# Eight-core two-layer decoder on Trainium2: the front end rebuilt, the context keys moved, the masks as bf16 products

## The chip, the cores and the metric

The kernel runs on all 8 cores of one Trainium2 chip. The batch of 32 sequences of 64 tokens is split, so each core has 4 sequences (256 tokens of 128 features) and reads all the weights for itself, 12 MB in float32. Nothing passes between cores. The metric is the device time of the slowest core in microseconds (us): the median of the runs before is 193.5, from 193.32 to 193.56.

## What is computed

The reference, cut to the calls and to the first block, which the change rebuilds (`_layernorm` has no gain and no shift):

```python
x = x + mamba(_layernorm(x))                    # in_proj, conv, scan over 64 steps, out_proj
x = x + cross_attention_0(_layernorm(x), ctx, mask)   # 16 heads of 64, mask and causal
x = x + experts_0(_layernorm(x))                # 8 experts of 256, two chosen per token
x = x + attention_1(_layernorm(x))              # 16 heads of 8, rotary, causal
x = x + cross_attention_1(_layernorm(x), ctx)   # 16 heads of 8, causal
x = x + experts_1(_layernorm(x))                # 8 experts of 512

def mamba(x):
    u, x_gate = jnp.split(x @ in_proj_w, 2, axis=-1)
    u = jax.nn.silu(conv3(u) + conv_b)
    delta, b, c = jnp.split(u @ x_proj_w, [D_INNER, D_INNER + D_STATE], axis=-1)
    delta = jax.nn.softplus(delta @ dt_proj_w + dt_proj_b)
    a = -jnp.exp(A_log)
    # for each token: h = exp(delta*a)*h + delta*b*u ; y = sum_s h*c
    y = (ys + u * D_param) * jax.nn.silu(x_gate)
    return y @ out_proj_w
```

## The kernel before

A core's 256 tokens are two **streams** of 128 tokens (t = 0 and 1), each a tile of 128 partitions by 128 features. Each engine has its own instruction list. After a straight **front** (lines 681 to 693 on TensorE, 783 to 813 on ScalarE, 853 to 861 on GpSimd, 1086 to 1117 on VectorE) `run` (line 215) interleaves the steps of the two streams by the counts in `TURNS`, a table written by hand: so many steps of stream 0, so many of stream 1, and so on. Each engine issues strictly in that order and waits on semaphores, so a step that waits holds everything behind it on its engine. `WARM` and the constants `WARM_START` (13), `WARM_NORM` (3), `WARM_CONV` (5) put products of zeros on TensorE in places where it would idle; line 410 (`mm`) records nearly every product, so the tiles tell them apart.

**Transfers.** SyncE issues all of them in one queue, in order (line 389 on): x_in, `first` (all constants, w_in, conv weights), `mamba`, ctx, `keys0`, the mask, `attnx`, `attn0`, `moe0`, `attn1`, `moe1`, b_2.

**Front.** VectorE takes the statistics of x (L878 to L880); GpSimd raises the variance to -0.5 (L821), with the exponent in a column of `first`; VectorE normalises (L885), TensorE transposes (L424), ScalarE copies out (L703); `in_proj` makes u and the gate; ScalarE and VectorE make the convolution (L788, L1098, L1099), ScalarE the silu (L791, L794). `x_proj` then gives the raw steps, a copy (L800) takes them to SBUF, `dt_proj` multiplies by w_dt, ScalarE adds the bias (L805), and softplus is a chain of five over both streams at once: L1111 (minus the absolute value), L808 (exp), L810 (ln), L1113, L1114, with L1115 and L1117 behind. The scan of either stream starts after that.

**Scan.** For each stream 8 steps of two states each: `spread` (TensorE) broadcasts rows of b and c into PSUM, L894 multiplies by b (VectorE), L718 makes four decays (ScalarE), L902 is the scan (VectorE), L728 copies c, L840 weighs (GpSimd), `add` sums on TensorE. In stream 0's part lie the keys (`keys0`, L707) and values (`values_c`, L1083) of the context for attention 0, and, after stream 0's last scan, `context` (L905): keys and values of the context for cross attention 1 and the mask tile for attention 0, all on VectorE for both streams at once.

**Attention.** Attention 0: L958 adds the mask tile to the scores, L961 takes the maximum, L964 subtracts, L738 is exp, L968 and L969 the sum, L845 the division on GpSimd. Attention 1 and 2: `mask1` (L1000) adds the causal mask on VectorE, `max1` is a maximum on VectorE (L1003) and a subtraction on GpSimd (L850), then exp. The two expert stages follow attention 0 and attention 2: `up` and `down` on TensorE, activations on ScalarE and VectorE, and L1078 adds each expert's share.

## Time and profile before

| | |
|---|---|
| median of the runs | 193.5 us (193.32 to 193.56) |
| the profiled execution | 192.69 us; span of its slowest core (core 4) 190.8 |
| spans of the 8 cores | 187.1 to 190.8 us |
| TensorE matmul busy | 158.8 us, 83% |
| VectorE busy | 124.4 us, 65% |
| ScalarE busy | 74.2 us, 39% |
| GpSimd busy | 43.7 us, 23% |
| transfers | 12.01 MB read, busy until about 43 us |

A span runs from a core's first to its last instruction; the execution's time is 1.9 us longer than the longest span. In the views "idle before" is the time in which an engine waited, and the name behind it is what came last. A product in float32 shows as two instructions. The busy time of TensorE holds the warming products.

### The profile page before, as it was taken

What the parts mean: (1) busy time and instruction counts of PE and PEld (TensorE: products, weight loads), DVE (VectorE), ACT (ScalarE), POOL (GpSimd) and SP (SyncE); (2) the same over time, 40 slices, a digit from 0 to 9 for tenths busy, and PEclk for the clock granted to TensorE, in tenths of its full rate; (3) what the DMA queues carried; (4) which work ended last, traced back from release to release, by engine and by line L of the source; (5) the groups of instructions that cost most, each with busy time, mean ns of one, the idle gap of its engine ahead of it and who ended that gap; (6) DMA issues with size and microseconds to landing.
All of it is one profiled execution on the core that took longest, in us unless ns stands there. A gap on an engine that the chain in (4) does not pass through costs nothing.

```text
span 190.8 us, 3554 instructions; the slowest of 8 cores (187.1 to 190.8 us)
## 1 busy us (share of the span) xinstructions
PE 158.8 (83%) x1382; PEld 123.6 (65%) x1382; DVE 124.4 (65%) x314; ACT 74.2 (39%) x184; POOL 43.7 (23%) x50
## 2 busy tenths in 40 slices
PE   7698847988379976968999997698786789999994
PEld 2257625656258854736999996355444478998994
DVE  3133369999999795474479999975362574774453
ACT  2156699852566701362414321022325155253310
POOL 3200005643067544305010010231414130100000
PEclk9979975799957999999999999969999999999999
DMA  5999999950000000000000000000000000000000
GB/s 97 302 278 268 293 342 377 323 244 0 0 0 3 0 0 0 3 3 0 3 0 0 5 0 2 0 3 0 0 3 0 0 5 0 0 5 0 0 3 28
DMA packets 1905, 12.37 MB, mean 65 GB/s; under 512 B 344, under 2 KB 864, under 8 KB 1376
## 3 DMA queue, kind: packets, MB, share of 16 engines
q1 hardware_dynamic: 1888, 12.14, 20.4%
q8 instruction: 11, 0.18, 0.4%
q14 instruction: 6, 0.05, 0.1%
HBM read 12.01 MB, written 0.13 MB: 64 GB/s over the span
## 4 chain that ended last, share of the span: by engine, by line
PE 48%; DVE 11%; issue 8%; POOL 6%; ACT 4%; POOLq 0%; DVEq 0%
PE ps L410 45%; DVE scores L1000 2%; POOL scores L850 2%; POOL swept L840 2%; PE ps L562 2%; ACT probsT L742 2%; DVE row_max L1003 1%; ACT scores L738 1%; PE ps L424 1%; POOL scores L845 1%; DVE xn L885 1%; POOL rstd L821 1%; DVE scores L964 1%; DVE scores L958 1%; DVE row_sum L968 1%
## 5 line engine op out<-in xcount | busy, mean ns | idle before, releaser
L410 PE MATMUL ps<-xT,pack_moe 128*128 128x128 f32 x256 | 33.2, 277 | 0.0
L410 PEld LDWEIGHTS ps<-xT,pack_moe 128*128 128x128 f32 x256 | 30.6, 192 | 0.5 <-issue 0.5
L410 PE MATMUL ps<-warm 128*128 128x512 bf16 x92 | 28.4, 434 | 1.2 <-DVE warm L1086 1.2
L840 POOL TENSOR_TENSOR swept<-swept,c_copy 128x512 f32<-128x512 f32 x16 | 20.3, 1272 | 34.0 <-DVE swept L902 33.1
L410 PE MATMUL ps<-pack_moe,swept 128*128 128x128 f32 x192 | 26.4, 280 | 1.3 <-DVE x_res L1078 1.2
L410 PEld LDWEIGHTS ps<-pack_moe,swept 128*128 128x128 f32 x192 | 23.4, 192 | 2.3 <-issue 2.0
L718 ACT ACTIVATE decay<-late,pack_mamba 128x128 f32<-128x128 f32 x64 | 19.9, 392 | 3.8 <-DVE swept L902 3.8
L902 DVE TENSOR_TENSOR_SCAN swept<-decay,ps 128x512 f32<-128x512 f32 x16 | 19.5, 1220 | 2.6 <-ACT decay L718 1.3
L821 POOL TENSOR_TENSOR rstd<-var_eps,pack_first 128x1 f32<-128x1 f32 x12 | 6.6, 551 | 61.7 <-DVE var_eps L880 57.5
L410 PE MATMUL ps<-swept,pack_first 128*128 128x256 f32 x64 | 19.6, 456 | 0.7 <-POOL swept L840 0.7
L703 ACT COPY xT<-ps 128x128 f32<-128x128 f32 x12 | 3.2, 267 | 36.2 <-PE ps L424 36.2
L410 PEld LDWEIGHTS ps<-swept,pack_first 128*128 128x128 f32 x64 | 13.6, 225 | 4.6 <-POOL swept L840 2.2
L410 PEld LDWEIGHTS ps<-warm 128*128 128x128 bf16 x92 | 9.6, 112 | 10.5 <-issue 5.8
L1078 DVE SCALAR_TENSOR_TENSOR x_res<-ps,gate,x_res 128x128 f32<-128x128 f32 x32 | 10.9, 347 | 8.1 <-PE ps L410 7.2
L774 ACT ACTIVATE swept<-ps,pack_moe 128x128 f32<-128x128 f32 x32 | 9.0, 371 | 10.0 <-PE ps L410 10.0
L894 DVE TENSOR_TENSOR ps<-late,ps 128x512 f32<-128x512 f32 x16 | 11.1, 692 | 1.5 <-PE ps L410 1.0
L742 ACT COPY probsT<-ps 128x1024 f32<-128x1024 f32 x6 | 6.1, 1011 | 13.0 <-PE ps L562 13.0
L410 PE MATMUL ps<-bc_split,sel 96*128 96x128 bf16 x64 | 6.6, 265 | 5.2 <-DVE ps L894 3.7
L850 POOL TENSOR_TENSOR scores<-scores,row_max 128x1024 f32<-128x1024 f32 x4 | 7.6, 1902 | 14.1 <-DVE row_max L1003 14.1
L769 ACT ACTIVATE gated<-ps 128x256 f32<-128x256 f32 x16 | 6.0, 384 | 11.3 <-PE ps L410 11.3
L410 PEld LDWEIGHTS ps<-bc_split,sel 96*128 96x128 bf16 x64 | 5.5, 122 | 7.5 <-DVE ps L894 4.6
L1060 DVE TENSOR_SCALAR swept<-ps,pack_moe 128x128 f32<-128x128 f32 x32 | 8.9, 342 | 0.0
(147 smaller groups left out, 231.5 us busy)
## 6 DMA issues: line engine op xcount, KB each, us to landing
pack_moe<-in_moe SPq DMA_DIRECT2D x1, 4120.0 KB, 36.6
pack_moe<-in_moe SPq DMA_DIRECT2D x1, 3076.0 KB, 25.2
pack_attn<-in_attn SPq DMA_DIRECT2D x1, 1088.0 KB, 16.0
pack_keys<-in_keys SPq DMA_DIRECT2D x1, 1024.0 KB, 10.8
pack_mamba<-in_mamba SPq DMA_DIRECT2D x1, 754.0 KB, 7.4
pack_attn<-in_attn SPq DMA_DIRECT2D x1, 514.0 KB, 25.8
pack_first<-in_first SPq DMA_DIRECT2D x1, 475.0 KB, 5.6
pack_attnx<-in_attnx SPq DMA_DIRECT2D x1, 385.0 KB, 12.3
```

Of the source, the lines that this page charges most:

```text
L410: return pe.matmul(out_ap, lhsT, rhs, start=start, stop=stop)
L718: ins = act.activation(decay[:, s % RING, i, c, :], delta[:, c, cols(t)], ACT.Exp, scale=a_neg[:, c, n:n + 1])
L742: act.copy(probsT[:, t].rearrange("p h q -> p (h q)"), banks(t, probs_bank(k))).then_inc(pT_ready[t], 1)
L769: act.activation(gated[:, t, e % RING, :], at(t, e % RING, C0 * P), ACT.Tanh, scale=0.5).then_inc(tanh_done[t], 1)
L774: ins = act.activation(hidden[:, t, e % RING, c, :], at(t, bank_slot(m, e) % RING)[:, c * P:(c + 1) * P], ACT.Relu, bias=b_1[:, e, c:c + 1])
L821: pool.tensor_tensor(rstd[:, t:t + 1], var_eps[:, t:t + 1], kc[:, K_HALF + t:K_HALF + t + 1], ALU.pow).then_inc(rstd_ready[t], 1)
L840: pool.tensor_tensor(weighed[:, s % RING], state[:, s % RING], c_rows, ALU.mult).then_inc(hc_done[t], 1)
L850: pool.tensor_tensor(v, v, row_max[:, t, :].unsqueeze(2).to_broadcast([P, HEADS, S]), ALU.subtract).then_inc(shifted[t], 1)
L894: dve.tensor_tensor(at(t, 2).rearrange("p (i c t) -> p i c t", i=PAIR, c=NC), du[:, :, cols(t)].unsqueeze(1).to_broadcast([P, PAIR, NC, P] ...
L902: dve.tensor_tensor_scan(state[:, s % RING].rearrange("p i c t -> p (i c t)"), decay[:, s % RING].rearrange("p i c t -> p (i c t)"), at(t, 2),
L1060: ins = dve.tensor_scalar(hidden[:, t, e % RING, c, :], at(t, bank_slot(m, e) % RING)[:, c * P:(c + 1) * P], b_1[:, e, c:c + 1], 0.0, ALU. ...
L1078: dve.scalar_tensor_tensor(x_res[:, t, :], at(t, 3, D), gate[:, t, e:e + 1], x_res[:, t, :], ALU.mult, ALU.add).then_inc(acc_done[t], 1)
```

## The change

It does six things.

1. **Transfers by use.** `first` is split: `lead` (identity, conv weights), then `w_in`, then `mamba`, ctx, `keys0`, `shape` (the other constants and w_out), `attn0`, `attnx`, and the rest. The exponent column is a memset on GpSimd. b_dt (one row) and the mask are issued by ScalarE on its own queue.
2. **Step projections fused.** `fuse_steps` multiplies w_xd by w_dt on TensorE while u is still in the convolution; VectorE copies the product (`w_step`); the steps are then one product with u, with the bias as a product of one row. `x_proj`, `dt_proj`, L800 and L805 are gone.
3. **Softplus per stream.** A new step `steps` for each stream: absolute value, exp, ln on ScalarE from PSUM, the split of b and c and the rest on VectorE. Stream 1's comes after stream 0's last scan. Three tables of ScalarE are loaded by hand, at the start, after the silu, and after the last decay.
4. **Context later.** Keys and values for cross attention 1 are made per stream, behind `out0`: the bias on ScalarE, the widening of the keys on GpSimd, the values on VectorE.
5. **Masks as bf16 products.** A product of an identity (or a repeated diagonal) with the mask, in bf16, opens each accumulation of scores; L958 and L1000 are gone, the maximum and the subtraction read PSUM, and the subtraction of `max1` is on VectorE instead of GpSimd.
6. **Orders.** `TURNS` is rewritten for all engines; `WARM_START` goes from 13 to 9, `WARM_CONV` from 5 to 0.

```diff
-WARM_START, WARM_NORM, WARM_CONV, WARM_DT = 13, 3, 5, 0
+WARM_START, WARM_NORM, WARM_CONV = 9, 3, 0
...
-            load("first")
+            load("lead")
+            load("w_in")
             load("mamba")
             sp.dma_start(ctx_in[:], a["ctx"]).then_inc(ctx_loaded, 16)
             load("keys0")
-            sp.dma_start(mask_in[:], a["mask"].partition_broadcast(P)).then_inc(mask_loaded, 16)
+            load("shape")
+            load("attn0")
             load("attnx")
-            load("attn0")
...
+            def fuse_steps():
+                pe.wait_ge(loaded["mamba"], 16)
+                for m in range(NC):
+                    for c in range(NC):
+                        ins = mm(ps[:, 7, m * DI:(m + 1) * DI], w_xd[:, c, m * P:(m + 1) * P], w_dt[:, c, :], c == 0, c == NC - 1)
+                ins.then_inc(inproj_done, 1)
+
+            def steps_of(t):
+                if t == 0:
+                    pe.wait_ge(ones_set, ROW)
+                    pe.wait_ge(small_loaded, 32)
+                    pe.wait_ge(wstep_ready, 1)
+                    pe.wait_ge(u_ready, NC)
+                z = ps[:, (3, 7)[t], 0:NC * P]
+                for m in range(NC):
+                    mm(z[:, m * P:(m + 1) * P], b_dt[:, m * P:(m + 1) * P], ones_row, True, False)
+                    for c in range(NC):
+                        ins = mm(z[:, m * P:(m + 1) * P], w_step[:, c, m * P:(m + 1) * P], u_act[:, c, cols(t)], False, c == NC - 1)
...
             def scores0(t):
...
+                for u in range(2):
+                    mm(at(t, u), ident16[:], bias0[:, cols(t)].unsqueeze(1).to_broadcast([P, HP // 2, P]), stop=False)
...
             def scores1(t, k):
...
+                later = turn16[:, P + (k - 1) * S:P + k * S].unsqueeze(1).to_broadcast([P, HQ, S])
+                for quad in range(NQ):
+                    mm(at(t, quad, HQ * S), turn16[:, 0:P], later, stop=False)
...
         @block.scalar
...
+            def steps_of(t):
+                act.wait_ge(z_done[t], 1)
+                e = dt_e[:, :, cols(t)]
+                act.activation(e, ps[:, (3, 7)[t], 0:NC * P].rearrange("p (c t) -> p c t", c=NC), ACT.Abs).then_inc(soft_step[t], 1)
+                act.wait_ge(soft_step[t], 1)
+                act.activation(e, e, ACT.Exp, scale=-1.0).then_inc(soft_step[t], 1)
+                act.wait_ge(soft_step[t], 2)
+                act.activation(e, e, ACT.Ln, bias=1.0).then_inc(soft_step[t], 1)
...
+            act.preload_act_table_set("silu_and_others")
+            act.dma_start(b_dt, a["b_dt"]).then_inc(small_loaded, 16)
+            act.dma_start(mask_in[:], a["mask"].partition_broadcast(P)).then_inc(small_loaded, 16)
...
         @block.gpsimd
...
-            def max1(t, k):
-                pool.wait_ge(max_ready[t], k)
-                v = scores[:, t, :].rearrange("p (r j) -> p r j", j=S)
-                pool.tensor_tensor(v, v, row_max[:, t, :].unsqueeze(2).to_broadcast([P, HEADS, S]), ALU.subtract).then_inc(shifted[t], 1)
+            def context(t, k):
+                if k == 0:
+                    pool.wait_ge(loaded["shape"], 16)
+                    pool.wait_ge(kx_lin[t], 1)
...
+                    pool.tensor_tensor(Kx[1][:, 2 * t:2 * t + 2], keys, heads, ALU.mult).then_inc(kx_wide[t], 1)
...
         @block.vector
...
+            dve.wait_ge(loaded["lead"], 16)
+            dve.tensor_copy(ident16[:], ident)
+            dve.wait_ge(small_loaded, 32)
+            link(dve.tensor_scalar(bias0[:], mask_in[:], -NEG, NEG, ALU.mult, ALU.add))
             for c in range(NC):
+                dve.wait_ge(conv_mid, c + 1)
...
+            dve.wait_ge(inproj_done, 4)
+            dve.tensor_copy(w_step.rearrange("p c t -> p (c t)"), bank(7)).then_inc(wstep_ready, 1)
```

The order in which TensorE's list begins, behind `in_proj`, is now `fuse_steps`, the transposes of ctx, `steps` of stream 0, two `keys0`, `spread 0 0`, two `keys0`, `values_c`. On VectorE it is, after stream 0's last scan: the last `values_c`, `steps` of stream 1, `gate_y 0`, scan 1 0. In attention 0 TensorE has `context 0` between `out0 0` and `probs 1 0`, and `context 1` between `out0 1` and the third `up`.

## Rows read from the trace of the kernel before

**Rows 1.** The page's head and its part 1: busy us, share, instructions.

```profile
span 190.8 us, 3554 instructions; the slowest of 8 cores (187.1 to 190.8 us)
PE 158.8 (83%) x1382; PEld 123.6 (65%) x1382; DVE 124.4 (65%) x314; ACT 74.2 (39%) x184; POOL 43.7 (23%) x50
```

**Rows 2.** Windows by stage: us; busy of PE, PEld, DVE, ACT, POOL; clock; DMA.

```profile
9.40:27.80 18.40, 13.46 (x59) 10.47 (x58) 7.16 (x17) 12.69 (x23) 0.00 (x0) 0.87 1.00 294
27.80:68.20 40.40, 33.88 (x232) 25.13 (x231) 37.46 (x49) 24.82 (x74) 20.00 (x17) 0.81 0.33 118
68.20:90.70 22.50, 16.53 (x208) 11.72 (x206) 13.45 (x22) 6.31 (x9) 7.54 (x6) 1.00 0.01 1
90.70:119.00 28.30, 27.02 (x290) 26.10 (x290) 23.32 (x87) 7.82 (x23) 1.55 (x3) 1.00 0.01 2
119.00:154.00 35.00, 27.80 (x270) 15.25 (x270) 20.67 (x48) 8.50 (x15) 9.19 (x10) 0.95 0.01 1
154.00:190.80 36.80, 33.68 (x311) 32.39 (x310) 20.10 (x84) 12.21 (x40) 2.45 (x2) 1.00 0.02 5
```

**Rows 3.** DMA issues: what, size in KB, us from issue to landing.

```profile
pack_keys<-in_keys SPq DMA_DIRECT2D x1, 1024.0 KB, 10.8
pack_mamba<-in_mamba SPq DMA_DIRECT2D x1, 754.0 KB, 7.4
pack_first<-in_first SPq DMA_DIRECT2D x1, 475.0 KB, 5.6
mask_in<-in_mask SPq DMA_DIRECT2D x1, 32.0 KB, 10.1
```

**Rows 4.** Timeline of the front: start, us, engine, line, operation.

```profile
4.15 0.15 DVE L880 TENSOR_SCALAR var_eps<-mean_var 128x1 f32<-128x1 f32 x1
6.85 1.08 POOL L821 TENSOR_TENSOR rstd<-var_eps,pack_first 128x1 f32<-128x1 f32 x2 [4.20 <-DMA pack_first<-in_first]
9.46 3.30 PE L410 MATMUL ps<-xT,pack_first 128*128 128x256 f32 x8
12.60 0.48 DVE L1098 SCALAR_TENSOR_TENSOR early<-ps,pack_first,early 128x252 f32<-128x252 f32 x1 [4.20 <-ACT early L788]
15.15 2.83 PE L410 MATMUL ps<-u_act,pack_mamba 128*128 128x256 f32 x12 [1.32 <-ACT u_act L794]
22.21 1.28 ACT L810 ACT_TABLE_LOAD   x1
23.51 0.63 ACT L810 ACTIVATE early<-early 128x512 f32<-128x512 f32 x1
25.66 0.07 DVE L1115 MEMSET late<- 128x8 f32 x1
27.82 1.22 DVE L902 TENSOR_TENSOR_SCAN swept<-decay,ps 128x512 f32<-128x512 f32 x1 [1.34 <-ACT decay L718]
```

**Rows 5.** The scans on core 3, whose span is also 190.8 us.

```profile
L902 DVE TENSOR_TENSOR_SCAN swept<-decay,ps x16: 1219/1220/1221, 25.8 to 65.4; 128x512 f32<-128x512 f32 x16
```

**Rows 6.** Timeline between stream 0's last and stream 1's first scan.

```profile
45.61 1.21 DVE L912 TENSOR_SCALAR bias<-mask_in 128x256 f32<-128x256 uint8 x1
47.19 1.22 DVE L927 TENSOR_TENSOR Kx<-kT,pack_first 128x1024 f32<-128x1024 f32 x1
50.78 1.22 DVE L902 TENSOR_TENSOR_SCAN swept<-decay,ps 128x512 f32<-128x512 f32 x1
```

**Rows 7.** Groups by line, then one timeline row: attention's subtractions and mask additions.

```profile
L850 POOL TENSOR_TENSOR scores<-scores,row_max 128x1024 f32<-128x1024 f32 x4 | 7.6, 1902 | 14.1 <-DVE row_max L1003 14.1
L1000 DVE TENSOR_TENSOR scores<-ps,pack_first 128x1024 f32<-128x1024 f32 x4 | 4.9, 1220 | 4.5 <-PE ps L410 4.5
125.16 1.06 DVE L986 TENSOR_TENSOR kT<-late 128x128 f32<-128x128 f32 x1
```

**Rows 8.** Windows of shorter stretches, with the granted clock in the third column from the end.

```profile
9.50:12.40 2.90, 2.90 (x9) 2.33 (x8) 0.00 (x0) 0.93 (x2) 0.00 (x0) 0.52 0.86 273
26.00:34.00 8.00, 6.25 (x20) 4.43 (x21) 6.33 (x8) 7.64 (x24) 3.38 (x3) 0.50 1.02 356
```

331 lines of the change are left out of this document (168 added, 163 removed), and 12 rows, old and new, of the table TURNS.

## The prediction, made before the changed kernel had run

> **What bounds the kernel now.** I read the windows by stage first [rows 2], against part 1 of the page [rows 1]. The two expert stages, 90.7 to 119 and 154 to 190.8, are TensorE's: 27.0 of 28.3 us and 33.7 of 36.8 busy. The scan stage, 27.8 to 68.2, is VectorE's: 37.5 of 40.4. The front up to 27.8 belongs to no engine: 13.5, 7.2, 12.7 and 0 us busy in 18.4; it is a chain of short steps that hand over to each other. Attention 0 and attentions 1 and 2 (119 to 154) are chains too, no engine over 80%. So time can be won in the front one for one, in the scan stage by taking work off VectorE, in the attentions where a link of the chain goes, and none is to be had in the expert stages, where every new product on TensorE costs its full time.
>
> Then the timeline of the front [rows 4] and the transfers [rows 3]. The variance of both streams is ready at 4.3, but GpSimd starts at 6.85, because its exponent column lies in `first`, which lands at 1.17 + 5.6 = 6.8. The in_proj products run from 9.46 to 12.76; the convolution starts at 12.60, the products with u at 15.15, softplus's ln table loads at 22.21, delta is ready at 25.7 and the first scan starts at 27.82, 12.7 us after u.
>
> **The front, step by step.** Core 4's times.
> - Transfers: before w_in is complete 128 + 68 + 256 = 452 KB have to arrive instead of 603. 603 KB had landed at 6.8, x (128 KB) at 2.9, so about 124 KB per us: `lead` about 4.0, w_in 5.6 to 6.0. `mamba` is complete after 1125 KB instead of 1357; that was at 1.65 + 7.4 = 9.05, and the 232 KB less at about 300 KB per us [rows 2] give 8.3. `keys0` was complete at 13.4, now 12.5.
> - Norms: the exponents wait for nothing, so the two powers (0.54 each) follow the variances, at 3.75 and 4.3, and the normalised tiles are ready at 4.7 and 5.25. The 9 warming products at 0.43 end at 5.0. Two transposes, two copies, three warming products: in_proj starts at about 7.0 instead of 9.46, and TensorE has not idled before it.
> - in_proj took 3.30 us for 8 instructions at a granted clock of 0.52 [rows 8]; the same count of instructions at clock 1.00 takes 0.214 each (12 in 2.83 us less the last's drain, [rows 4]), so 1.7. End at 8.7.
> - Convolution: now per half, 8.05 to 10.05, u ready at 10.45 (before 15.0). No table load lies in between.
> - Fused weights: 8 instructions, 8.7 to 10.5 (w_dt is there at 8.3), copy 0.67 on VectorE to 11.35. This, not u, is what the step product waits for: 0.9 us of slack for u.
> - Steps of stream 0: 12 instructions of 128 columns, about 1.45, then b and c 0.45: z at 12.85, b and c at 13.3. ScalarE: absolute value, exp, ln on 256 columns, 0.47 + 0.38 + 0.38 with their handovers, to 14.2. VectorE: the split at half its width (five operations, 1.35) to 14.65, then 0.42 + 0.42 + 0.05: delta at 15.55. Before, from z (19.9) to delta it was 5.8 us; now 2.7: half the width, and one table load (1.28, [rows 4]) less on the chain. The second of the two loads saved lies before the decays and was hidden.
> - TensorE's keys of two heads stand ahead of spread 0 0: 13.35 to 15.25, then spread to 15.85; the copy of keys on ScalarE (0.59) ends at 15.85 and the four decays (1.28) at 17.15. First scan at **17.2 instead of 27.82: 10.6**.
>
> Core 3, with the same span, ran in_proj without the half clock and had its first scan at 25.8 [rows 5]; for it the gain is 8.6. The time is the slowest core's, so I take the middle, **9.6**.
>
> The Trainium skill speaks to the table loads ("ScalarE: Activation LUTs", What ACT_TABLE_LOAD costs): a load of about 1.28 us plus a drain of about 1.38, 2.66 for each switch. The trace has the load at 22.21 to 23.49 and the next activation at 23.51 [rows 4], so the load agrees and no drain stands on this chain. By the page's sum each load taken off the chain would be worth 1.4 us more.
>
> **The scan stage.** VectorE sheds the context work, 0.46 + 1.21 + 0.42 + 1.22 + 0.85 = 4.2 us between 45.2 and 49.2, ahead of stream 1's first scan at 50.78 [rows 6]. The mask conversion and its minimum move to the front, where VectorE waits anyway (5.5 to 8; cover 1.3 us, see the slow rival). What comes in is `steps` of stream 1, 1.35 + 0.95 = 2.3, and a cast of 256 columns (0.4) in mix 0. Stream 1's first decay now waits for its delta, about 0.4 more than before. The fourth copy of values moves behind scan 0 7 and costs the same. 4.2 - 2.3 - 0.4 - 0.4 = **1.1**; one step remains 2.05 us, L894 and L902 back to back. ScalarE's part of `steps 1` hides under scans 5 to 7.
>
> **Attention 0 and experts 0.** Adding the mask goes from VectorE (1.23) and becomes 2 products of 512 bf16 columns, 0.43, behind the wait for the queries: stream 1's chain gains 0.8. It is given back: the context's products (0.65) now stand between out0 0 and probs 1 0, the widening (GpSimd, 512 columns, 1.27 like a weighing) and the addition of values (0.58) ahead of stats 0 2. By my count stream 0's norm comes at 89.85 + shift instead of 89.8, so experts 0 starts at most 0.2 earlier, and in it TensorE, the bound, gets 0.65 for stream 1's context. The norm of stream 1 is 1.1 later, hidden by three steps of experts. Sum **-0.45**. Bounds: -1.5 (the widening late on both) to +0.8 (all of it hidden).
>
> **Attentions 1 and 2.** A link was mask 1.22, maximum 1.22, subtraction on GpSimd 1.90 [rows 7]: 4.4 with handovers. It becomes 0.43 of products, maximum, subtraction on VectorE 1.24 (L964 took 1.22 for it): 2.95. VectorE's load is unchanged, and the addition that took 1.06 instead of 0.29 beside GpSimd's subtraction [rows 7] is free of it, 0.77. Four links, but few count. The stretch between project1 1 and scores1 1 1 is held by 12 warming products to 129.6, and VectorE now does the subtraction of stream 0 ahead of rotate 1: gain 0.5 to 0.9. For the link of attention 2 in stream 0, -0.43 + 2.5, of which ScalarE's exp standing ahead of turn_out 1 1 and the five warming products of out1 1 1 take back most: values1 0 2 comes about 1.0 earlier. norm 0 5 is no longer behind mask1 1 2 (xn at 152.89 with its root at 152.35): 0.5. Sum **1.5**, from 0 to 4. Experts 1: same products, no change.
>
> **Sum.** 9.6 + 1.1 - 0.45 + 1.5 = 11.75. 192.69 - 11.75 = 180.9 for the profiled execution; the median stood 0.8 above it, so **181.7**.
>
> **Rivals.**
> 1. *The clock.* TensorE was granted 0.50, 1.2 instead of 2.4 GHz, in 26 to 34, after standing idle from 23 to 26.6, and in in_proj after 1.7 idle us [rows 8]. If it is granted half in the new front, fusing (+1.7), steps and b, c (+1.5) and keys (+1.9) are on the chain, less 0.9 of slack: +4.2, 186. For: fewer warming products, and transfers that decide the start of fusing. Against: from 1.2 to 15.8 I find no idle stretch over half a microsecond.
> 2. *More from the attentions.* Nothing takes back the shorter links: 2.5 more, and context hidden, 1.2 more: 178. Against: the order of the engines is strict.
> 3. *The transfer of keys* in front of spread 0 0: if it lands later than 13.35, each us is a us; at 16 the time is 184.4. For: keys has 1 MB and three more transfers are in flight. Against: it was complete at 13.4 with 232 KB more ahead of it.
> 4. *Slower: the small transfers.* VectorE now waits for the mask ahead of the convolution, and TensorE for both ahead of the steps. The mask landed at 3.45 + 10.1 = 13.6 [rows 3], in order behind keys0. If ScalarE's queue is served only when SyncE's has nothing pending (about 43), the convolution starts at 44.7 and the first scan is at 43 + 9.5 = 52.5: 217 us. In general the first scan is at landing + 9.5; up to 7.7 it costs nothing, and from 7.7 + 11.75 = 19.5 on the kernel is slower than before. Against: a queue of its own has no keys before it, and 33 KB are 0.1 us of bandwidth; issued at about 2.5 I expect it at 4.5 to 7. The Trainium skill ("DMA: Bandwidth & Descriptors", Queues, rings and completion order) says that an engine takes turns between its queues packet by packet; no row here has two loading queues to show it, and by it the mask would be early and 217 us excluded.
> 5. *The change does not do what it says*: the front is no shorter, since the fused weights wait for `mamba` as x_proj could have. Then only 2.1 us remain: 191.4. Against: x_proj started at 15.15 with `mamba` there since 9.05.
>
> **Chances.** Forecast 0.71, clock 0.12, attentions 0.08, keys 0.04, small transfers 0.04, not as said 0.01. The forecast's own range is 179.5 to 184; with rivals 1, 2 and 3 the range is **177.3 to 187**. A measurement of this kernel tells about 0.2% (0.4 us) from no change. Faster 0.95, same 0.01, slower 0.04.
>
> **What would show it.** First scan near 17 on every core; the mask landing before 8; in_proj at clock 1.00 and starting at 7; fusing from 8.7 to 10.5; VectorE's first L902 of stream 1 about 21.5 after the first of stream 0 (before 23); experts 0 some 0.5 us longer; 33.5 us from 119's counterpart to the first product of experts 1. Wrong would be: a first scan after 20; TensorE at half clock between 7 and 16; idle time of TensorE before a transfer in the front; the widening on GpSimd ahead of a norm that TensorE waits for.

## The result and the profile after

The changed kernel took 183.57, 183.83 and 185.73 us beside 193.5 before; a fourth run in a state in which TensorE is granted a lower clock (196.52) is left out. The ratio to the kernel before is 0.9525 (95% interval 0.9448 to 0.9603), 4.7% faster. The forecast was 181.7 with a range of 177.3 to 187.0: the side and the range held; two of the three runs lie 1.9 and 2.1 us above the forecast, the third 4.0. The profiled execution took 183.57, and its slowest core is core 3.

The page's head and part 1, which answer to [rows 1]:

```profile
span 181.8 us, 3639 instructions; the slowest of 8 cores (178.6 to 181.8 us)
PE 159.1 (88%) x1415; PEld 124.8 (69%) x1415; DVE 120.8 (66%) x323; ACT 71.8 (40%) x184; POOL 37.4 (21%) x50
```

TensorE does as much as before, VectorE 3.6 us less, GpSimd 6.3 less. What went is waiting time.

Windows by stage on core 3, which answer to [rows 2] (us; busy of PE, PEld, DVE, ACT, POOL; clock; DMA):

```profile
7.90:20.76 12.86, 12.07 (x59) 10.07 (x60) 6.44 (x20) 7.88 (x18) 0.00 (x0) 0.87 1.02 337
20.76:60.40 39.64, 34.55 (x228) 25.34 (x227) 35.89 (x52) 26.66 (x77) 19.97 (x17) 0.83 0.49 169
60.40:84.10 23.70, 19.12 (x286) 13.75 (x284) 11.57 (x22) 7.02 (x10) 7.66 (x7) 1.00 0.01 2
84.10:114.50 30.40, 29.27 (x271) 27.04 (x263) 26.29 (x97) 8.01 (x22) 2.59 (x4) 1.00 0.00 1
114.50:145.50 31.00, 25.96 (x269) 14.96 (x262) 16.84 (x38) 8.48 (x15) 3.46 (x7) 1.00 0.01 2
145.50:181.80 36.30, 33.18 (x310) 31.97 (x309) 20.52 (x85) 11.96 (x40) 0.55 (x1) 1.00 0.02 5
```

Four marks in each core's timeline cut the span the same way in every kernel: the first scan, the last scan's start, the first product of experts 0 and that of experts 1. The cores run one program, so the eight of them show how much of a stage is fixed and how much is the clock's. The table gives us for each stretch, before and after. "Slowest" is core 4 before and core 3 after; "undisturbed" is core 6 before and core 0 after, two cores whose TensorE lost little to half clock.

| stretch | forecast gain | mean of 8 cores | slowest | undisturbed |
|---|---|---|---|---|
| to the first scan | 9.6 | 26.57 to 20.17: 6.4 | 27.82 to 20.76: 7.1 | 25.76 to 19.58: 6.2 |
| first to last scan | 1.1 | 38.99 to 37.09: 1.9 | 39.16 to 38.39: 0.8 | 38.62 to 36.76: 1.9 |
| to experts 0 | with the next 1.05 | 24.94 to 24.98: 0.0 | 24.94 to 24.98: 0.0 | 24.93 to 24.98: 0.0 |
| experts 0 to experts 1 | | 61.67 to 61.12: 0.55 | 62.14 to 61.11: 1.0 | 61.04 to 61.14: -0.1 |
| experts 1 to the end | 0 | 37.51 to 36.54: 1.0 | 36.74 to 36.56: 0.2 | 36.75 to 36.54: 0.2 |
| sum | 11.75 | 9.8 | 9.0 | 8.1 |

The front gave 3 us less than forecast, the scans a little more, and the rest came out near its sum, but not for the reasons given, as the last two columns say.

The front's timeline on core 3, which answers to [rows 4]:

```profile
4.24 1.09 POOL L863 TENSOR_TENSOR rstd<-var_eps,half 128x1 f32<-128x1 f32 x2 [3.27 <-DVE var_eps L926]
5.28 1.09 POOL L903 MEMSET V<- 128x576 f32 x2
5.36 1.09 DVE L931 TENSOR_SCALAR xn<-x_in,mean_var,rstd 128x128 f32<-128x128 f32 x1 [0.18 <-POOL rstd L863]
7.07 0.30 DVE L1145 TENSOR_SCALAR bias<-mask_in 128x256 bf16<-128x256 uint8 x1 [0.55 <-DMA mask_in<-in_mask]
7.92 3.64 PE L425 MATMUL ps<-xT,pack_w_in 128*128 128x256 f32 x8 [0.44 <-DMA pack_w_in<-in_w_in]
9.92 0.48 DVE L1150 SCALAR_TENSOR_TENSOR early<-ps,pack_lead,early 128x252 f32<-128x252 f32 x1 [2.54 <-ACT early L844]
11.39 1.89 PE L425 MATMUL ps<-pack_mamba 128*128 128x256 f32 x8
12.81 1.28 ACT L851 ACT_TABLE_LOAD   x1
13.32 0.69 DVE L1153 COPY early<-ps 128x512 f32<-128x512 f32 x1 [1.50 <-PE ps L425]
14.27 0.45 PE L425 MATMUL ps<-early 1*128 1x128 f32 x2 [0.77 <-DVE early L1153]
16.46 0.38 ACT L763 ACTIVATE early<-ps 128x256 f32<-128x256 f32 x1 [1.85 <-PE ps L425]
16.89 0.29 DVE L957 CAST bc_split<-ps 96x128 bf16<-96x128 f32 x1 [1.75 <-PE ps L425]
17.32 0.42 ACT L767 ACTIVATE early<-early 128x256 f32<-128x256 f32 x1
18.33 0.42 DVE L964 SCALAR_TENSOR_TENSOR late<-ps,early 128x256 f32<-128x256 f32 x1
20.76 1.22 DVE L948 TENSOR_TENSOR_SCAN swept<-decay,ps 128x512 f32<-128x512 f32 x1 [0.81 <-ACT decay L755]
```

The DMA issues of the same core, which answer to [rows 3] (KB, us from issue to landing); they were issued at 1.19 (lead), 1.66 (w_in), 2.13 (mamba) and 3.07 (keys):

```profile
pack_keys<-in_keys SPq DMA_DIRECT2D x1, 1024.0 KB, 11.8
pack_mamba<-in_mamba SPq DMA_DIRECT2D x1, 673.0 KB, 7.8
pack_w_in<-in_w_in SPq DMA_DIRECT2D x1, 256.0 KB, 6.2
pack_lead<-in_lead SPq DMA_DIRECT2D x1, 68.0 KB, 3.9
```

The table load stands behind u and its 1.28 us beside TensorE's work: nothing on the chain waits for it. w_in lands at 7.9, and TensorE's last wait before in_proj is for it; in_proj then runs at half clock on this core (3.64 for 8 instructions), and the fused weights start at 11.4. Over the eight cores, in_proj's products stand 0.43 us apart instead of 0.21, all or most of them, on five (1, 2, 3, 5, 6). On cores 3 and 6 the profile's clock falls to 0.50 there. On 1, 2 and 5 its clock rows begin only at 10.1 to 10.5, when the products become quick, so a window ahead of that wrongly prints 1.00; there the spacing of the products is the evidence.

### The profile page after: what moved, and what is told of

Its sections match the earlier page's. It is cut to its first block, busy times and chain, and to the rows that moved or that the text cites. A ratio compares the mean times of both kernels' runs of the same rounds, so it can differ in the third digit from the quotient of the medians.

```text
span 181.8 us, 3639 instructions; the slowest of 8 cores (178.6 to 181.8 us)
## 1 busy us (share of the span) xinstructions
PE 159.1 (88%) x1415; PEld 124.8 (69%) x1415; DVE 120.8 (66%) x323; ACT 71.8 (40%) x184; POOL 37.4 (21%) x50
## 3 DMA queue, kind: packets, MB, share of 16 engines
q1 hardware_dynamic: 2032, 12.20, 20.5%
## 4 chain that ended last, share of the span: by engine, by line
PE 42%; issue 20%; DVE 11%; POOL 3%; ACT 2%; DVEq 0%; POOLq 0%
PE ps L425 40%; DVE swept L948 2%; POOL rstd L863 2%; DVE ps L940 2%; DVE xn L931 1%; PE ps L439 1%; POOL x_res L871 1%; POOL swept L882 1%; DVE scores L1015 1%; DVE row_max L1012 1%; ACT scores L791 1%; ACT probsT L795 1%; DVE stats L924 1%; ACT early L799 1%; PE ps L591 0%
## 5 line engine op out<-in xcount | busy, mean ns | idle before, releaser
L425 PE MATMUL ps<-warm 128*128 128x512 bf16 x83 | 24.0, 407 | 1.2 <-DVE warm L1136 1.2
L425 PE MATMUL ps<-swept,pack_lead 128*128 128x256 f32 x64 | 19.8, 456 | 1.4 <-POOL swept L882 1.4
L948 DVE TENSOR_TENSOR_SCAN swept<-decay,ps 128x512 f32<-128x512 f32 x16 | 19.5, 1221 | 2.0 <-ACT decay L755 0.8
L863 POOL TENSOR_TENSOR rstd<-var_eps,half 128x1 f32<-128x1 f32 x12 | 6.6, 549 | 67.2 <-DVE var_eps L926 67.2
L425 PEld LDWEIGHTS ps<-swept,pack_lead 128*128 128x128 f32 x64 | 13.6, 225 | 6.5 <-POOL swept L882 3.6
L425 PEld LDWEIGHTS ps<-warm 128*128 128x128 bf16 x83 | 8.3, 108 | 8.0 <-issue 3.1
L439 PE MATMUL ps<-pack_lead,xn 128*128 128x128 f32 x12 | 3.9, 325 | 6.1 <-DVE xn L931 6.0
```

The source lines that it names most:

```text
L425: return pe.matmul(out_ap, lhsT, rhs, start=start, stop=stop)
L439: pe.transpose(at(t, norm_bank(l), P), xn[:, t, :], ident).then_inc(xnT_done[t], 1)
L863: pool.tensor_tensor(rstd[:, t:t + 1], var_eps[:, t:t + 1], half[:, t:t + 1], ALU.pow).then_inc(rstd_ready[t], 1)
L948: dve.tensor_tensor_scan(state[:, s % RING].rearrange("p i c t -> p (i c t)"), decay[:, s % RING].rearrange("p i c t -> p (i c t)"), at(t, 2),
```

## The experiments

Each is judged by the marks above, in the mean of all eight cores. The first scans of the changed kernel lie between 19.25 and 21.20 on its cores, and their mean is 20.17; experiments 11 and 12, which leave the front as it is, have means of 20.24 and 20.44, so a difference of 0.3 in the mean tells nothing. All changes are against the changed kernel unless the text says otherwise.

**1. What sets the start of in_proj.** First GpSimd's clearing of the ones tiles, which lies beside the second normalisation.

```diff
-            for t in range(STREAMS):
-                stats_root(t, 0)
...
             pool.wait_ge(ones_set, ONES)
+            for t in range(STREAMS):
+                stats_root(t, 0)
```

> The changed kernel with GpSimd's fills of V ahead of the powers for the first norms instead of behind them. In the changed kernel the first fill (1.09 us) and the second normalisation on VectorE run together and the latter takes 1.09 instead of 0.35. Theory (the transfer of w_in gates the front): the second tile is ready 0.75 us earlier, in_proj still starts when w_in is there (7.6 to 8.3), first scan unchanged within 0.3 us of the mean 20.2, time unchanged within 0.5. Rival (the late tile lets TensorE idle, and the clock is halved for it): in_proj runs at clock 1.00 on all cores, first scan 0.8 us earlier on those cores that had it at 0.5, time 0.5 to 1 shorter.

Measured: the second normalised tile takes 0.35 on all cores instead of 1.09, and the first scan comes at 20.5 in the mean (20.2 without the edit). in_proj still starts at 7.3 to 8.7, at half clock on four cores; w_in landed at 7.9 in the mean. Ratio 0.9532 (0.9411 to 0.9654). So the collision is real and cost nothing that can be told here, since w_in came later.

**2. w_in on the other queue.**

```diff
             load("lead")
-            load("w_in")
...
+            act.dma_start(packs["w_in"][:], a["w_in"]).then_inc(loaded["w_in"], 16)
             act.dma_start(b_dt, a["b_dt"])
```

> The changed kernel with w_in issued by ScalarE as its first transfer, at 0.8 instead of 1.66 us, in its own queue beside x and lead. Theory (the front waits for w_in, and w_in for its place among the transfers): w_in lands about 1.5 us earlier, near 6.4, in_proj starts at 6.9, but fusing cannot start before mamba (9.9), so the first scan comes 0.5 to 1.2 earlier than 20.2 and the time falls by as much. Rival (the 16 engines are the limit, not the queue): w_in lands at the same time within 0.3, and nothing changes.

w_in landed at 4.7 in the mean, but x later, so that the first normalised tile began at 4.95 to 6.55 (4.2 to 4.8 without the edit). The first scan came at 21.1, none the better (20.9 on the six cores that were not granted a lower clock in that run). What w_in gained, x paid: it landed at 4.4 in the mean instead of 3.1. Both expectations missed, the theory by the first scan and the rival by w_in's landing, 3 us earlier.

**3. The slower rival's mechanism: mask and step bias behind keys0 on SyncE's queue.**

```diff
             load("keys0")
+            sp.dma_start(b_dt, a["b_dt"]).then_inc(small_loaded, 16)
+            sp.dma_start(mask_in[:], a["mask"].partition_broadcast(P)).then_inc(small_loaded, 16)
```

> The changed kernel with the row b_dt and the mask issued by SyncE behind keys0, as the mask was before, instead of by ScalarE at the start. Theory (the slow rival of the prediction): the mask lands near 15, the convolution waits for it on VectorE, the first scan is at landing plus 9.5, about 24.5 instead of 20.2, and the time grows by about 4. Rival: what follows the convolution waits for mamba and keys anyway, first scan at most 2 later.

Timeline of core 0 (the second number is the duration):

```profile
7.21 1.93 PE L427 MATMUL ps<-xT,pack_w_in 128*128 128x256 f32 x8
9.44 1.99 PE L427 MATMUL ps<-pack_mamba 128*128 128x256 f32 x8 [0.31 <-DMA pack_mamba<-in_mamba]
13.64 0.29 DVE L1145 TENSOR_SCALAR bias<-mask_in 128x256 bf16<-128x256 uint8 x1 [7.23 <-DMA mask_in<-in_mask]
26.68 1.22 DVE L948 TENSOR_TENSOR_SCAN swept<-decay,ps 128x512 f32<-128x512 f32 x1 [0.74 <-ACT decay L757]
```

The window from 15 to 25 us on the same core (the clock is the third number from the end):

```profile
15.00:25.00 10.00, 8.28 (x29) 6.73 (x30) 4.81 (x17) 4.61 (x10) 0.00 (x0) 0.51 1.02 342
```

VectorE waits 7.23 us for the mask with the convolution queued behind it, and the first scan is at 26.7 in the mean: 6.5 later, 190.04 us for the kernel in its one run. The mechanism is as told, its price larger: 13 us from the landing to the first scan, where the forecast had 9.5. TensorE, which had waited for the convolution, is granted half its clock for 10 us from about 15 on (13 on core 4) on every core, up to shortly before the first scan. And the first two rows show what nobody had expected: in_proj starts 0.8 us *earlier* than in the changed kernel and runs at full clock on all eight cores, and so do the fused weights, at 8.7 to 9.6. All that had changed there was that two small transfers, 33 KB together, were gone from ScalarE's queue.

**4. The transfers alone, put on the kernel before**: lead and w_in split from `first` and loaded ahead of it, GpSimd's exponent set by a memset.

```diff
-            load("first")
+            load("lead")
+            load("w_in")
             load("mamba")
+            load("first")
```

> The kernel before with one part of the change: first split into lead, w_in and the rest (behind mamba), and the exponent filled by GpSimd. Everything else as before. Theory: norms no longer wait for a transfer, in_proj starts near 8 instead of 9.5 and the whole follows, 1.5 to 2 us shorter (191.8). Rival: w_in lands no earlier than first did (6.8), and the time is the same within 0.4.

in_proj starts at 6.3 to 7.7, at full clock on every core, and the first scan is at 24.4 in the mean instead of 26.6; the ratio is 0.9857 (0.9749 to 0.9965). So this order of the transfers, with the mask still behind keys0, is worth 2.1 us at the first scan. The changed kernel's order is not the same, since its mask goes first on ScalarE's queue, and in_proj starts there at 8.0 in the mean instead of 6.9. The convolution starts at 8.6 to 10.1, but the products with u only at 11.2 to 12.6, since this kernel still loads a table between.

**5. Fusing undone**: TensorE forms the x-projection from u at the same place, VectorE copies that, and z multiplies it by w_dt.

```diff
+                pe.wait_ge(u_ready, NC)
...
-                        ins = mm(ps[:, 7, m * DI:(m + 1) * DI], w_xd[:, c, m * P:(m + 1) * P], w_dt[:, c, :], c == 0, c == NC - 1)
+                        ins = mm(ps[:, 7, m * T:(m + 1) * T], w_xd[:, c, m * P:(m + 1) * P], u_act[:, c, :], c == 0, c == NC - 1)
...
-                        ins = mm(z[:, m * P:(m + 1) * P], w_step[:, c, m * P:(m + 1) * P], u_act[:, c, cols(t)], False, c == NC - 1)
+                        ins = mm(z[:, m * P:(m + 1) * P], w_dt[:, c, m * P:(m + 1) * P], w_step[:, c, cols(t)], False, c == NC - 1)
```

> The changed kernel with the fusing undone: TensorE waits for the activated convolution and forms the x-projection from it (8 products at the same place in its order), VectorE copies that instead of the fused weights, and z uses w_dt on the copy. Theory: this part of the change was worth what its operations last after u. In the changed kernel core 3 had u at 12.8, the copy's end at 14.0 and z from 14.27. Now 8 products from 13.0 (1.0 at full, 1.9 at half clock), the copy 0.7 and 0.25 of hand-over: z from 15.1 to 15.9, the first scan 0.8 to 1.6 later, about +1.1, and the kernel +0.8 to +1.4. Rival: at the clock that the front really has, the convolution comes so late that the copy of the fused weights was late beside it too: the first scan moves by 0.3 or less, and the kernel by nothing that can be told.

On six cores the first scan is at 22.1 to 23.5, on the two that fall to half clock once more behind the longer wait at 25.3 and 25.4. From in_proj's start it is 14.2 us on the six instead of 12.2: fusing is worth 2.0 us, and 2.7 in the mean of all eight with the clock. The first scan itself is 3.1 later in the mean, but in_proj started 0.45 later in that run, behind w_in. Ratio to the kernel before 0.9674 (0.9591 to 0.9756). Both expectations had it too small.

**6. The steps of both streams in the front**, as the kernel before has them (only the order of the engines' work is changed: `steps 1` directly behind `steps 0` on TensorE, ScalarE and VectorE).

```diff
-    steps += [("steps", t)] + scan(t)
+    steps += ([("steps", t)] if t == 0 else []) + scan(t)
```

> The changed kernel with the step sizes of the second stream formed right behind those of the first, as before the change, but with the fused weights, the short loads and the hand-loaded tables kept. Theory (softplus per stream pays by its place): TensorE's second set of products (about 2.0 with its state rows), ScalarE's three activations (1.2) and VectorE's second set (2.5 with delta, du and the split) lie on the path: the first scan 1.5 to 3 later, and as the scans are bound by their own chain, little comes back behind it: the last scan ends 1 to 3 later and the kernel at +1 to +3. Rival: in the middle of the scans the same VectorE work (2.5) stands between two scans and comes back in full: the first scan 1.5 to 3 later, the last scan's end within 0.5 of the changed kernel's on undisturbed cores.

The first scan comes at 22.2 in the mean, 2.1 later, the stretch between first and last scan is 0.7 longer, not shorter, and the spans are 182.7 in the mean instead of 179.9. So the place of `steps 1` is worth 2.8 us, and the scans, whose sum of VectorE work should have shrunk by 2.3, gave nothing back. On core 4 the stretch is 36.8, as in the changed kernel, and between the two streams VectorE now waits for TensorE:

```profile
42.02 0.42 DVE L987 TENSOR_TENSOR y_sum<-y_sum,ps 128x256 f32<-128x256 f32 x1 [1.99 <-PE ps L417]
```

So in the place that the change gives it, the work of `steps 1` fills time in which VectorE would wait. The longer stretch of the other seven cores goes with half clock of TensorE in other and partly more places.

**7. The small transfers behind mamba.** Mask and step bias go to SyncE's queue between mamba and the context, and VectorE's conversion of the mask behind its copy of the fused weights.

```diff
             load("mamba")
+            sp.dma_start(b_dt, a["b_dt"]).then_inc(small_loaded, 16)
+            sp.dma_start(mask_in[:], a["mask"].partition_broadcast(P)).then_inc(small_loaded, 16)
...
             dve.tensor_copy(sel[:], k_scan[0:96, K_SEL:])
+            dve.wait_ge(small_loaded, 32)
+            link(dve.tensor_scalar(bias0[:], mask_in[:], -NEG, NEG, ALU.mult, ALU.add))
```

> The changed kernel with the step bias and the mask moved from the start of ScalarE's queue to SyncE's, directly behind the mamba pack, and VectorE's conversion of the mask moved behind its copy of the fused weights. Theory (the two small transfers hold back the first packs, found when they were taken off that queue in an earlier run: in_proj then started at 6.8 to 7.6 instead of 7.4 to 8.7, all at full clock): in_proj starts at 6.8 to 7.6 on all cores and takes 2.0 on each, the fused weights start at 8.7 to 9.7, and, as nothing ahead of the convolution waits for the mask, the first scan comes at 18.6 to 19.6 in the mean over the cores (20.2 in the changed kernel): the kernel 0.5 to 1.5 shorter. Rival: ahead of the first scan the order behind u decides, and key products (of a pack that lands at the same time as before) fill what is gained: the first scan within 0.3 of 20.2. A second rival: the mask's 146 packets delay the context and keys now, and the step bias lands behind 13: z waits for it, the first scan later than 20.5.

in_proj starts at 6.8 to 7.3 on seven cores, at full clock; core 7 has 7.93 and half clock. The first scan is at 18.9 in the mean of six cores, 1.3 ahead, as the theory had it; cores 2 and 3, granted a clock of 0.83, had it at 20.1 and 20.2, and the mean of all eight is 19.2. The quickest run took 181.52.

**8. The state rows ahead of the step sizes**, on top of 7 (TensorE's 4 products for b and c of stream 0 go ahead of z, so that VectorE's split of them is done when softplus ends).

```diff
                 if t == 0:
                     pe.wait_ge(u_ready, NC)
+                    gates_bc()
+                    pe.wait_ge(ones_set, ROW)
+                    pe.wait_ge(small_loaded, 32)
+                    pe.wait_ge(wstep_ready, 1)
```

> The run before, and besides, for the first stream, TensorE forms the state rows (4 products of 128x128 to 96 rows) ahead of the step sizes instead of behind them, so that VectorE's five small operations of the split are done before softplus ends. Theory: in the changed kernel on core 3 softplus ended at 17.74 but VectorE was in the split from 16.89 to 18.30, and delta began at 18.33: delta moves up by 0.55, less up to 0.1 that z starts later where the copy of the fused weights comes early: the first scan 0.4 to 0.6 ahead of the run before (18.1 to 19.1 in the mean). Rival: the scan's other input, the b rows spread by TensorE behind the key products, decides: the first scan within 0.15 of the run before.

Core 3's timeline:

```profile
15.08 0.42 ACT L771 ACTIVATE early<-early 128x256 f32<-128x256 f32 x1
15.53 0.42 DVE L966 SCALAR_TENSOR_TENSOR late<-ps,early 128x256 f32<-128x256 f32 x1 [0.88 <-ACT early L771]
17.97 1.22 DVE L950 TENSOR_TENSOR_SCAN swept<-decay,ps 128x512 f32<-128x512 f32 x1 [0.82 <-ACT decay L759]
```

VectorE now waits for softplus, not softplus for VectorE: delta starts 0.03 behind it instead of 0.6. The first scan comes at 17.8 to 18.3 on the four cores that ran in_proj at full clock; the mean of all eight is 18.76. The other four (2, 4, 5, 6) had it at 19.5. w_in was there by 6.8, and in_proj started at 7.9, at half clock. The second normalised tile took 1.09 beside GpSimd's memset, but on all eight cores, and it was ready at 5.9 to 6.5 on all. What sets the four apart is the clock: their three warming products ahead of in_proj already take 1.49 us instead of 0.81. Core 0, then core 2:

```profile
6.66 0.81 PE L427 MATMUL ps<-warm 128*128 128x512 bf16 x3
```

```profile
6.67 1.49 PE L427 MATMUL ps<-warm 128*128 128x512 bf16 x3
```

The collision that cost nothing in experiment 1 now stands on the way to in_proj: the transpose of the tile comes later than w_in on most cores. What it has to do with the clock the next experiment tells.

**9. Both, and the memsets first** (experiments 8 and 1 together).

> The earlier run with the small transfers behind mamba and the state rows first, and besides GpSimd sets the ones tiles (V) before its first two powers instead of behind them. In that run four cores (2, 4, 5, 6) had w_in at 6.7 but in_proj only at 7.9, at half clock (3.05 for 1.93): their second normalised tile took 1.09 beside GpSimd's memset instead of 0.35. Theory (with w_in no longer held back the normalisation is the gate): the second tile takes 0.35 on all cores, in_proj starts at 6.7 to 7.3 and takes 1.93 on all, the first scan is at 17.8 to 18.4 on all eight cores, mean 18.1 (18.76 in that run, 20.2 in the changed kernel); a kernel of 180.0 to 181.5, 2.0 to 3.5 below the changed one. Rival: the memset first delays the powers, as they wait behind 2.2 to 3.3 of memsets on GpSimd, or the mamba pack becomes the gate (9.2): the first scan 18.5 or later in the mean, the kernel as the earlier run.

Core 3's timeline:

```profile
5.34 0.35 DVE L932 TENSOR_SCALAR xn<-x_in,mean_var,rstd 128x128 f32<-128x128 f32 x1 [0.19 <-POOL rstd L865]
7.00 1.89 PE L427 MATMUL ps<-xT,pack_w_in 128*128 128x256 f32 x8
9.20 1.99 PE L427 MATMUL ps<-pack_mamba 128*128 128x256 f32 x8 [0.30 <-DMA pack_mamba<-in_mamba]
18.00 1.22 DVE L949 TENSOR_TENSOR_SCAN swept<-decay,ps 128x512 f32<-128x512 f32 x1 [0.82 <-ACT decay L759]
```

in_proj starts at 6.0 to 7.1 and is at full clock on all eight cores, and the first scans lie at 17.6 to 18.4, mean 18.07: 2.1 ahead of the changed kernel and 8.5 ahead of the kernel before. The runs took 180.87, 181.36, 181.79 and 183.07; ratio to before 0.9427 (0.9345 to 0.9508). All four lie below the three runs of the changed kernel, though the intervals of the two ratios overlap; in the marks the gain is plain. With the memsets first no core of this experiment or the next has half clock in in_proj; where the mask was moved but the collision stayed, it was one core in experiment 7, four in experiment 8 and none in experiment 3.

**10. Which of the two transfers it is**: the kernel of 9 with the step bias (one row of 1 KB) alone put back at the start of ScalarE's queue.

```diff
-            sp.dma_start(b_dt, a["b_dt"]).then_inc(small_loaded, 16)
...
+            act.dma_start(b_dt, a["b_dt"]).then_inc(small_loaded, 16)
```

> The run with the small transfers behind mamba, the state rows first and the memsets first, with one thing put back: the step bias (1 KB, one row) is again issued from ScalarE's queue at the start; the mask (32 KB, 256 bytes for each of 128 partitions) stays on SyncE's behind mamba. It tells which of the two held back the first packs. In the kernels with both on ScalarE's queue, w_in landed at 7.7 to 8.4 in the mean over the cores and mamba at 10.0 to 10.2; with none there at 6.0 to 6.3 and 8.8 to 9.2. Theory (the mask's 128 small packets): w_in stays at 6.0 to 6.4, mamba at 8.9 to 9.3, first scan at 17.9 to 18.3 in the mean (18.07 in the run without). Rival (any use of a second queue at the start, whatever its size): w_in at 7.5 or later, mamba at 9.8 or later, in_proj at half clock on several cores and the first scan at 19 or later.

w_in lands at 5.8 and mamba at 8.7 in the mean, the first scan is at 17.8. The bias costs nothing, so it is the mask, with 256 bytes for each of 128 partitions. The kernel's times, 181.97 to 185.22 us beside 194.92 to 197.2 for the kernel before, do not tell it from experiment 9's; the landings do. That the small size of the mask's packets is the reason, and not its place or its bytes, was not tried.

**11. Attention: the subtraction of the maximum back on GpSimd**, with VectorE copying the scores out of PSUM instead.

```diff
-                dve.tensor_tensor(rows_of(t).rearrange("p (q h) j -> p q h j", q=NQ), s_ps, top_of.unsqueeze(3).to_broadcast([P, NQ, HQ, S]),
-                                  ALU.subtract).then_inc(shifted[t], 1)
+                dve.tensor_copy(rows_of(t).rearrange("p (q h) j -> p q h j", q=NQ), s_ps).then_inc(sum_ready[t], 1)
...
+                pool.tensor_tensor(v, v, row_max[:, t, :].unsqueeze(2).to_broadcast([P, HEADS, S]), ALU.subtract).then_inc(shifted[t], 1)
```

> The changed kernel, but in attentions 1 and 2 VectorE copies the masked scores out of PSUM instead of subtracting the maximum, and GpSimd subtracts, as it did before the change. So the link scores, maximum, subtraction has its old length again (0.43 of products, 1.22, 1.22, 1.90 with hand-overs, against 0.43, 1.22, 1.22). Measure: the stretch from the first product of experts 0 to that of experts 1, which is 61.1 on every core of the changed kernel. Theory (few of the four links count): on a core whose TensorE has the full clock there, the kernel before needs 61.04 for this stretch, with two context products less (0.84) in it, so the shorter links and the other order won 0.8 to 0.9 in all: the stretch becomes 61.8 to 62.3. Rival (the step of the forecast): 1.5 was won by the links, and the doubled interference of GpSimd with VectorE (0.77) besides: 62.6 to 63.4. A third: if TensorE falls to half clock behind the longer wait, as it did in the kernel before on four of eight cores at 122 to 127, about 1.1 more on those cores.

Timeline rows and two windows of core 2, with rows left out where the dots stand:

```profile
115.70 1.90 POOL L891 TENSOR_TENSOR scores<-scores,row_max 128x1024 f32<-128x1024 f32 x1 [1.94 <-DVE scores L1056]
116.17 1.58 DVE L1042 TENSOR_TENSOR kT<-late 128x128 f32<-128x128 f32 x1
...
138.14 1.06 ACT L790 ACTIVATE scores<-scores 128x1024 f32<-128x1024 f32 x1 [5.42 <-POOL scores L891]
```

```profile
130.00:132.00 2.00, 2.00 (x7) 0.99 (x6) 0.00 (x0) 0.81 (x3) 0.10 (x1) 0.50 0.04 8
140.00:142.00 2.00, 2.00 (x10) 1.79 (x10) 0.99 (x5) 0.06 (x1) 0.56 (x1) 0.50 0.00 0
```

All theories fall: the stretch from experts 0 to experts 1 grows from 61.1 to 66.0 to 67.1. Three links lie one behind the other. ScalarE's exponentials of core 2 start at 117.64, 125.79 and 138.14 instead of 115.81, 122.68 and 132.76, 1.8, 3.1 and 5.4 later. The addition to kT that took 0.29 takes 1.58 beside GpSimd. And TensorE, waiting longer, is at half clock in one or two places between 120 and 145 on every core, where the changed kernel has it at none. The longer stretch holds both, the links and the clock: with one such place it is 66.5 (cores 5 and 6), with two 66.0 to 67.1.

**12. The context's products done twice**, to price the place they were given.

```diff
+                    mm(at(t, 0, P), w_qkvx[:, D:2 * D], ctxT[:, cols(t)])
                     mm(at(t, 0, P), w_qkvx[:, D:2 * D], ctxT[:, cols(t)]).then_inc(cx_done[t], 1)
                 else:
+                    project_values(BANKS * t + 1, ctxT, w_qkvx, (2 * t, 2 * t + 1))
```

> The changed kernel with the context's products (keys 128x128 and values, both streams) done twice in place, with the same result. It prices the place that the change gives them. Stream 0's stand in attention 0 ahead of the probabilities' products (0.7 of TensorE), stream 1's in experts 0 (0.84). Theory (the forecast's step): each is on the path of its stage: from the last scan's start to the first product of experts 0 it is 24.98 on every core and becomes 25.5 to 25.7, and the stretch to experts 1, 61.1, becomes 61.8 to 62.0. Rival: attention 0 is a chain with no engine over 80%, so stream 0's lie in a gap of it: 24.9 to 25.1; stream 1's cost their full time.

On seven of eight cores the stretch to experts 0 is 25.4 (24.98 without), and that to experts 1 is 61.3 (61.1). So 0.45 of 0.7 us shows in attention 0, where the theory had 0.5 to 0.7, and only 0.2 of 0.84 in experts 0, where it had 0.7 to 0.9. TensorE does not quite set the pace there.

## Why the prediction was right or wrong

**The signs that it had named.** Of the four signs of being wrong, three were seen: the first scan came after 20 on five of eight cores, TensorE was at half clock between 7 and 16, and it stood idle before a transfer. The fourth was not: on core 0 GpSimd is done with the widening before the variance is there (78.57 against 78.90). The total came near all the same, and that is luck in part: in the mean of the cores the 3 us missing in the front are made up by 0.8 more in the scans and by clock regained behind 120 us, which no term of the sum had.

**Transfers: the step that failed.** The forecast took lead at 4.0, w_in at 5.6 to 6.0, mamba at 8.3. Over the eight cores of the changed kernel they landed at 5.6, 7.8 and 10.0 in the mean. The forecast had divided bytes by the rate on SyncE's queue and left out what the mask, on the other queue, takes from it; it gave the mask "0.1 us of bandwidth". With the mask behind mamba (experiments 7 to 10) the means over the cores are 3.7 to 4.2, 5.8 to 6.3 and 8.7 to 9.2, which are the forecast's numbers but for 0.4 to 0.9 at mamba. It looked at the small transfers only as something that might come late, and the cost was that they came early.

How so small a transfer costs so much is only half seen. The second queue of the changed kernel's core 3 between 1 and 8 us (packets, MB, share of the 16 engines' time), and the window from 4 to 6 us on that core (last two numbers: DMA share, GB/s):

```profile
q10 hardware_dynamic: 146, 0.03, 1.9%
4.00:6.00 2.00, 1.21 (x4) 0.29 (x2) 1.61 (x7) 0.27 (x1) 1.76 (x4) 1.00 0.58 139
```

The same window on core 3 of experiment 10, without the mask:

```profile
4.00:6.00 2.00, 2.00 (x6) 0.69 (x5) 1.17 (x6) 0.27 (x2) 1.05 (x2) 1.00 0.81 235
```

The small packets take 1.9% of the engines' time, 0.13 us, and yet the engines are less busy and move less while they pass: in the mean of the eight cores 0.68 and 171 GB/s against 0.88 and 232. So it is neither the bytes nor the packets' own time; what holds the engines back is open.

**in_proj and the clock (rival 1).** Forecast: start at 7.0, full clock. Measured: 8.0 in the mean, at half clock on five cores. With the mask away: 6.0 to 7.1 and full clock on all (experiments 9 and 10). So the rival came true in part, for one stage and not for the chain. On cores 3 and 6 the clock fell as in_proj began; TensorE had stood idle on core 3 for 0.42 before the first normalised tile, 0.88 before the second and 0.44 before w_in. On cores 1, 2 and 5 the warming products ahead of in_proj were already slow (1.49 for three, 0.81 on the others), so there the clock did not come from the wait for w_in. Another term was wrong too, hidden behind w_in: the second normalised tile was forecast at 5.25 and was ready at 6.2 in the mean, since it took 1.09 beside GpSimd's memset.

**Fused weights.** Forecast 8.7 to 10.5; measured start 10.7 in the mean, right behind in_proj or at mamba's landing, duration 1.9 as told, copy done 2.6 after the start as told. Of the front's shortfall 2.0 us arise up to here.

**z, the second failed term.** Twelve instructions were taken at 1.45 in all; on core 3 they ran from 14.27 to 16.42, 2.15, at full clock. From the copy's end to softplus's first activation it was 2.45 us on core 3 (14.01 to 16.46), 0.9 more. softplus to delta's end was right (2.9 for 2.7), and so was the order. 17.2 + 2.0 + 0.9 = 20.1 is the measured mean, 20.17.

**Scans.** 1.9 measured on the mean and on an undisturbed core, 1.1 forecast. The forecast's own mark, 21.5 from the first scan of stream 0 to that of stream 1, was measured at 21.38 (22.97 before). But the sum had 1.1, which would have put that mark at 21.9, so mark and sum did not agree, and it was the mark that held: 1.6 won there, and 0.3 in stream 1's scans. On the slowest core, which is granted half clock all through 46 to 52, the stretch is 1.6 longer than on core 0.

**Attention 0 and experts 0.** Together with attentions 1 and 2 the forecast had 1.05. What stretch three gave is 0.0. The context's products cost 0.45 and 0.2 when added again (experiment 12), less than the 0.65 for each that the forecast had entered. Yet experts 0 did grow: from its first to its last product it takes 28.4 us instead of 27.6, before and after on undisturbed cores, where the forecast's mark was some 0.5. Doing the products once more is therefore no full measure of what they cost the first time, and what else is in the 0.8 was not looked for.

**Attentions 1 and 2: less than forecast, and more of it clock.** The slowest cores won 1.0 from experts 0 to experts 1, but an undisturbed core of the kernel before needed 61.04 and every core of the changed one needs 61.1. Split at the last product of experts 0, the part of the attentions went from 33.4 to 32.7 on undisturbed cores, 0.7 of the 1.5 forecast, which the 0.8 of experts 0 takes back; on the slowest cores it went from 34.5 to 32.7, and the further 1.1 is clock. Windows of cores 0 and 3 of the kernel before:

```profile
122.00:127.00 5.00, 4.95 (x25) 2.60 (x26) 4.00 (x10) 1.06 (x1) 1.90 (x1) 0.66 0.02 3
```

```profile
122.00:127.00 5.00, 4.34 (x36) 2.54 (x44) 4.18 (x10) 1.14 (x2) 1.90 (x1) 1.00 0.01 3
150.00:154.00 4.00, 3.40 (x15) 2.91 (x16) 1.92 (x5) 0.80 (x4) 1.90 (x1) 0.64 0.00 2
```

Core 0 (first fence) falls to half clock between 122 and 127 and needs 62.2 for the stretch; core 3 (second fence) does not and needs 61.04, but falls between 150 and 155, and its last stretch is 39.4 instead of 36.7. Seven of the eight cores of the kernel before have at least one such place between 120 and 157, and core 6 has none; in the changed kernel none has one between 54 and 179. Experiment 11 shows that the shorter links are what keeps it away in the new order: with them undone the half clock is back on all cores. It also shows the links, with the clock that goes with them, worth 5 to 6 us in the new order, while the old order had hidden them nearly all; why the old order could do that is not settled. No run takes back the masks' products, the hand-loaded tables or the new turns alone, so their shares are not known.

**Rival 4, slower.** Not the case: VectorE got the mask at 7.07. Experiment 3 shows its mechanism, and that its price had been set 3.5 us too low; TensorE's half clock behind the wait had not been counted. The Trainium skill ("DMA: Bandwidth & Descriptors", Queues, rings and completion order) has each DMA engine take turns between its queues, packet by packet. The trace agrees in so far as both queues were served side by side: the mask had landed by 7.07, ahead of w_in at 7.9 and 8 us ahead of keys0, all issued on the other queue. Turns alone do not give the failed step, as the mask's packets took 0.13 us of the engines' time and w_in came some 2 us late.

**The table loads.** As forecast, no load stands on the chain to the first scan, and no drain follows one. The Trainium skill's drain of about 1.38 ("ScalarE: Activation LUTs", What ACT_TABLE_LOAD costs) does not show here: on core 3 the silu ahead ends at 12.80, the load runs from 12.81 to 14.09, and the copy of the context behind it starts at 14.11.

## What to carry to other kernels

Price a transfer on a second queue by what it takes from the first as well as by when it lands: the mask's 128 rows of 256 bytes at the start of this kernel were dearer than their bytes, and cost nothing behind what was urgent. A chain of waits can cost twice, once in its own length and once in the clock that TensorE is granted after them, so compare all cores of a profile and not the slowest alone before crediting a gain to an edit. A collision that costs nothing today (GpSimd's memset beside a normalisation) can be the gate once the transfer ahead of it is mended; try the mends together.

## What the runs showed of the hardware

- A mask of 32 KB, broadcast as 256 bytes to each of 128 partitions from ScalarE's queue, delayed a 256 KB transfer on SyncE's queue from 5.8 to 6.3 us (means of five kernels) to 7.7 to 8.4 (six kernels); at the 124 KB per us of the forecast its bytes are worth 0.26 us. While it ran, the 16 engines were busy 0.68 of the time from 4 to 6 us, against 0.88 without it (experiment 10). A transfer of 1 KB in one row at the same place cost nothing.
- GpSimd's memset of 128x576 stretched VectorE's 128x128 normalisation from 0.35 to 1.09 us, its subtraction of 128x1024 stretched a 128x128 addition from 0.29 to 1.58.
- The conversion of the uint8 mask took 0.30 us with a bf16 result; with a float32 result it had been 1.21 in the middle of the scans [rows 6]; whether the type or the neighbouring work makes the difference was not tried.
- TensorE's half clock (1.2 for 2.4 GHz) comes on some cores and not on others at the same instruction of the same program (in_proj of the changed kernel: five of eight). A whole stage's length takes few values then: first scan to the end of the last is 38.0 us on six cores of the changed kernel, 38.9 and 39.6 on the two that spend longer at half clock.
